# A Perceiver block on eight cores: pairs 2 and 3 absorbed one by one, pairs 0 and 1 loaded and used one at a time

## The chip, the cores and the metric

The kernel runs on all 8 cores of one Trainium2 chip, each with its own program run and its own slice of the work; no core talks to another. The metric is the device time of the slowest core in microseconds (us). A core has TensorE (PE, matrix products, with PEld for its weight loads), VectorE (DVE), ScalarE (ACT), GpSimd (POOL) and SyncE (SP, which issues the DMAs here). Each engine takes its own instructions in the order in which they are written and waits at semaphores for the others.

## The reference, cut to what matters

Three layers on x (4 batches, 64 tokens, width 256): a cross attention to 1024 context tokens with 16 heads of width 64, a self attention with a bias, and a causal attention with a mixture of experts. The change touches the first alone:

```python
def _L0_xattn_ref(x, context, Wq, Wk, Wv, Wo, bo):
    q = (x @ Wq).reshape(B, N, HEADS, DIM_HEAD).transpose(0, 2, 1, 3)
    k = (context @ Wk).reshape(B, M, HEADS, DIM_HEAD).transpose(0, 2, 1, 3)
    v = (context @ Wv).reshape(B, M, HEADS, DIM_HEAD).transpose(0, 2, 1, 3)
    sim = jnp.einsum('bhid,bhjd->bhij', q, k) * scale
    attn = jax.nn.softmax(sim, axis=-1)
    out = jnp.einsum('bhij,bhjd->bhid', attn, v)
    out = out.transpose(0, 2, 1, 3).reshape(B, N, INNER)
    return out @ Wo + bo
x = x + _L0_xattn_ref(_layernorm(x, axis=-1), ctx_1024, ...)
```

## The kernel before

Core c has batch c // 2, with all of its 64 tokens and 1024 context tokens for the cross attention. The 16 heads go in 8 pairs; a pair's 2 x 64 queries fill 128 rows. Keys are never built: the queries are multiplied by the transposed Wk ("absorbed"), so that scores are absorbed queries times the raw context. To keep precision at the fast format, absorbed queries (`qp_hi`, `qp_lo`), context (`ctxT_hi`, `ctxT_lo`) and probabilities (`PT_hi`, `PT_lo`) are split in a rounded part, which ScalarE writes, and the rest, which VectorE writes, and each product is three passes.

For a pair p the steps are:

- `queries(u)` (L377): x times Wq for all pairs of a query unit, on TensorE; ScalarE and VectorE copy one half each into `Qblk` (L717, L864).
- `absorb(u)` (L391): `Qblk` times WkT for the pairs of an absorb unit, into PSUM bank C1, or B0 for unit 1 (L278); `split_query(u)` on ScalarE (L725) and then on VectorE (L877).
- `scores(p, h)` (L407): the products for one context tile of 512 tokens, two tiles a pair, in two PSUM banks of A. For pairs 0 and 1 the first tile is taken in halves of 256 tokens (`first_scores`, L422), as the context comes in; five units of context are split by `split_ctxT` (L731, L871).
- `row_max(p)` on VectorE, `exponentials(p)` on ScalarE, `inverse_sum(p)` (the reciprocal) on VectorE, the product with it on GpSimd (L1105), then `turn(p)`: eight transposes on TensorE, and `turned(p)` on ScalarE and VectorE.

Behind the scores of all eight pairs come the products of probabilities and context (`attend`), the values (`heads_T`) and the output product, then the other two layers. `keep_warm(n, ...)` (L358) is n products of zeros that nothing reads.

The orders are written out by hand, one list for each engine: TensorE from L496, ScalarE from L760, VectorE from L913, GpSimd from L1086. SP's loads are one queue from L310: x; Wq and WkT of pairs 0 and 1; the context's first tile in two halves; its second tile; Wq and WkT of pairs 2 and 3; those of pairs 4 to 7; then all that comes later. The units of the two steps stand in L43 and L44, and a semaphore of a load belongs to a query unit (L167, L168).

Of the kernel before, what the change touches and what calls it, by code (L numbers as in the profile page):

```python
# [5 lines left out]
P = 128  # L6
# [20 lines left out]
def perceiver_block(nc, a, out):  # L27
# [12 lines left out]
    NG = 2  # L40
    RT = NPAIR // NG
    ROWS = RT * 2 * NQ
    QUERY_UNITS = ((0, 1), (2, 3), (4, 5, 6, 7))  # L43
    ABSORB_UNITS = ((0,), (1,), (2, 3), (4, 5), (6, 7))  # L44
    CONTEXT_UNITS = ((0, 0, 1, 0, 256), (0, 1, 2, 0, 256), (0, 0, 2, 256, 512), (1, 0, 1, 0, 512), (1, 1, 2, 0, 512))
    NSET = 2
    NE = a["b2"].shape[0]
# [9 lines left out]
    with ctx:  # L57
        def sem(name):
            return ctx.enter_context(nc.semaphore(name))
# [104 lines left out]

        in_x = sem("in_x")
        in_consts = sem("in_consts")
        in_Wq = [sem(f"in_Wq_{u}") for u in range(3)]  # L167
        in_WkT = [sem(f"in_WkT_{u}") for u in range(3)]  # L168
        in_ctxT = [sem(f"in_ctxT_{i}") for i in range(3)]
        in_ctx = [sem(f"in_ctx_{h}") for h in range(2)]  # L170
        in_vec = sem("in_vec")
# [105 lines left out]

        def absorbed(u):  # L278

            bank = B[:, 0, :] if u == 1 else ABSORBED  # L280
            return bank[:, 0:len(ABSORB_UNITS[u]) * KD * P]

        def absorb_unit(p):
# [22 lines left out]
        def _(sp):  # L306
            def load(dst, src, landed):
                sp.dma_start(dst, src).then_inc(landed, 16)  # L308

            load(xr[:, :], a["x"], in_x)  # L310
            load(Wq[:, 0, :, 0:2 * P], a["Wq"][0][:, :, 0:2 * P], in_Wq[0])
            load(WkT[:, 0:2, :], a["WkT"][0][:, 0:2, :], in_WkT[0])
            for i in range(2):
                w = slice(i * BANK // 2, (i + 1) * BANK // 2)
                load(ctxT_raw[:, 0, :, w], a["ctxT"][0][:, :, w], in_ctxT[i])
            load(ctxT_raw[:, 1, :, :], a["ctxT"][1], in_ctxT[2])
            load(Wq[:, 0, :, 2 * P:4 * P], a["Wq"][0][:, :, 2 * P:4 * P], in_Wq[1])
            load(WkT[:, 2:4, :], a["WkT"][0][:, 2:4, :], in_WkT[1])
            load(Wq[:, 1, :, :], a["Wq"][1], in_Wq[2])
            load(WkT[:, RT:2 * RT, :], a["WkT"][1], in_WkT[2])  # L320
            load(consts[:, :], a["consts"], in_consts)
            for h in range(2):
                load(ctx_raw[:, h * JT // 2:(h + 1) * JT // 2, :], a["ctx"][h], in_ctx[h])
# [31 lines left out]
        def _(pe):  # L355
# [35 lines left out]
            def absorb(u):  # L391

                unit = ABSORB_UNITS[u]
                seen = [unit[0] in q for q in QUERY_UNITS].index(True)
                pe.wait_ge(in_WkT[seen], 16)
                pe.wait_ge(q_a, seen + 1)
                pe.wait_ge(q_v, seen + 1)
                if u > 1:
                    pe.wait_ge(qp_lo_ok, 1 if u == 2 else u)
                for i, p in enumerate(unit):  # L400
                    for k in range(KD):
                        w = slice((i * KD + k) * P, (i * KD + k + 1) * P)
                        last = mm(absorbed(u)[:, w], WkT[:, p, k * P:(k + 1) * P], Qblk[:, p, :, :],  # L403
                                  start=True, stop=True)
                last.then_inc(qp_mm, 1)
# [97 lines left out]
            queries(0)  # L503
            keep_warm(2, B[:, 1, :])
            absorb(0)
            absorb(1)
            keep_warm(3, B[:, 1, :])
            pe.wait_ge(in_ctxT[0], 16)
            keep_warm(2, B[:, 1, :])
            for half in range(2):  # L510
                first_scores(0, half)
                first_scores(1, half)
            scores(0, 1)
            queries(1)
            scores(1, 1)
            absorb(2)
            queries(2)
            for p in range(2, NPAIR):
                scores(p, 0)
                scores(p, 1)  # L520
                if p < 4:
                    absorb(p + 1)
                turn(p - 2)
            attend(0, 0, range(JT))
            turn(NPAIR - 2)
# [183 lines left out]
        def _(act):  # L709
# [21 lines left out]
            def split_ctxT(u):  # L731
                act.wait_ge(in_ctxT[(0, 0, 1, 2, 2)[u]], 16)
                h, k, k_end, w, w_end = CONTEXT_UNITS[u]
                copy(ctxT_hi[:, h, k:k_end, w:w_end], ctxT_raw[:, h, k:k_end, w:w_end]).then_inc(ctxT_hi_ok, 1)
# [28 lines left out]
            split_query(0)  # L763
            split_ctxT(0)
            split_ctxT(1)
            split_query(1)
            split_ctxT(2)
            split_ctxT(3)
            split_ctxT(4)
            queries(1)  # L770
            exponentials(0)
            split_query(2)
            exponentials(1)
            queries(2)
            for p in range(2, NPAIR):
                if p < 4:
                    split_query(p + 1)
                turned(p - 2)
                exponentials(p)
            sums_out(0, 0)  # L780
# [38 lines left out]
        def _(dve):  # L819
# [98 lines left out]
            split_query(0)  # L918
            split_ctxT(0)
            split_ctxT(1)  # L920
            split_query(1)
            split_ctxT(2)
            split_ctxT(3)
            split_ctxT(4)
            row_max(0)
            queries(1)
            split_query(2)
            inverse_sum(0)
            row_max(1)
            queries(2)  # L930
            for p in range(2, NPAIR):
                if p < 4:
                    split_query(p + 1)
                row_max(p)
                inverse_sum(p - 1)
                turned(p - 2)
            inverse_sum(NPAIR - 1)
            turned(NPAIR - 2)
# [272 lines left out]
```

## Time and profile before

| what | us |
|---|---|
| median of 3 runs | 121.9 (121.84 to 122.38) |
| the profiled execution | 121.84 |
| span of its slowest core, core 5 | 119.6 |
| spans of all cores | 116.8 to 119.6 |
| TensorE busy on core 5 | 110.8 (93%) |
| VectorE, ScalarE, GpSimd busy | 49.2, 34.6, 27.3 |

The profile shows one execution, on the slowest core. Times count from the core's first instruction. A row of the timeline gives the start, the time until the last of the group ends, engine, line, operation, what is written and read, and in brackets the idle time of the engine just before with what ended it. Matrix products of fp32 operands are carried out in two passes, so the profile counts twice as many of them as the program issues where neither operand is marked fp32r. Products overlap: the next one starts before the last one's end.

### The profile page before, as it was taken

The numbers are of one execution on the slowest core, as the hardware profiler recorded it, in microseconds if no ns is written. First come the engines' busy times: TensorE is split into PE (matmuls) and PEld (weight loads), VectorE is DVE, ScalarE is ACT, GpSimd is POOL, SyncE is SP. The second block draws the span as 40 slices with busy tenths as digits, with TensorE's granted clock in tenths as the row PEclk, the third lists the DMA queues.
The fourth block names the chain that finished last, engine by engine and source line by source line (L and its number), as shares of the span: only waits on it lengthen the run. The fifth ranks groups of instructions, "written<-read, shape, count | busy, mean of one in ns | idle before, by whom it ended". The sixth has DMA issues, their size and how long they took to land.

```text
span 119.5 us, 2324 instructions; the slowest of 8 cores (116.8 to 119.6 us)
## 1 busy us (share of the span) xinstructions
PE 111.4 (93%) x964; PEld 76.9 (64%) x964; DVE 49.2 (41%) x116; ACT 34.7 (29%) x78; POOL 27.3 (23%) x50
## 2 busy tenths in 40 slices
PE   5998998999999999999999998899999899999950
PEld 1355987889788888888788995547454333455510
DVE  0307456185958763044010003266627775140143
ACT  4017242567467553413202001151015010303000
POOL 6400003719699318000000000400320330000001
PEclk9999999999999999999999999999999999888887
DMA  1769999999700009989799985999989999810000
GB/s 32 147 157 393 370 310 225 210 414 435 248 28 5 0 0 313 304 296 252 302 329 302 296 302 203 324 288 302 302 251 264 308 406 357 324 66 0 0 0 11
DMA packets 5097, 27.10 MB, mean 227 GB/s; under 512 B 832, under 2 KB 2336, under 8 KB 3680
## 3 DMA queue, kind: packets, MB, share of 16 engines
q1 hardware_dynamic: 5088, 26.97, 71.8%
q8 instruction: 7, 0.11, 0.4%
q14 instruction: 2, 0.02, 0.1%
HBM read 26.93 MB, written 0.03 MB: 226 GB/s over the span
## 4 chain that ended last, share of the span: by engine, by line
PE 53%; issue 23%; DVE 7%; DMA 6%; POOL 5%; SPq 1%; ACT 1%; POOLq 1%; DVEq 0%
DMA ctxT_raw<-in_ctxT 6%; PE B L444 5%; PE A L416 5%; PE A L418 5%; PE A L417 5%; PE C L366 4%; PE C L368 4%; PE C L367 4%; PE A L366 3%; PE A L368 2%; PE A L367 2%; PE C L403 2%; PE C L491 2%; POOL rstd L1075 2%; SPq L308 1%
## 5 line engine op out<-in xcount | busy, mean ns | idle before, releaser
L1075 POOL TENSOR_TENSOR rstd<-mv,pw 64x1 f32<-64x1 f32 (+1 forms) x6 | 3.3, 543 | 62.5 <-DVE mv L845 46.6
L361 PE MATMUL B<-warm 128*128 128x512 bf16 x51 | 15.4, 434 | 1.3 <-POOL warm L1086 1.3
L1105 POOL TENSOR_SCALAR X<-X,rowinv 128x1024 f32<-128x1024 f32 x8 | 9.0, 1126 | 23.6 <-DVE rowinv L904 23.6
L898 DVE TENSOR_TENSOR PT_lo<-B,PT_hi 128x512 fp32r<-128x512 f32 x16 | 10.2, 682 | 7.1 <-ACT PT_hi L711 7.1
L888 DVE TENSOR_REDUCE negmax<-A 128x1 f32<-128x1024 f32 x8 | 9.8, 1219 | 5.3 <-PE A L418 5.3
L416 PE MATMUL A<-ctxT_hi,qp_hi 128*128 128x512 f32 x28 | 11.6, 414 | 0.3 <-DVE qp_lo L880 0.3
L418 PE MATMUL A<-ctxT_hi,qp_lo 128*128 128x512 f32 x28 | 11.0, 392 | 0.0
L417 PE MATMUL A<-ctxT_lo,qp_hi 128*128 128x512 f32 x28 | 11.0, 391 | 0.0
L711 ACT ACTIVATE PT_hi<-B 128x512 fp32r<-128x512 f32 x16 | 8.7, 600 | 7.5 <-PE B L444 7.5
L740 ACT ACTIVATE X<-A,negmax 128x1024 f32<-128x1024 f32 x8 | 9.0, 1121 | 4.1 <-DVE negmax L888 4.1
L361 PEld LDWEIGHTS B<-warm 128*128 128x128 bf16 x51 | 4.7, 106 | 7.8 <-issue 3.0
L366 PE MATMUL C<-PT_hi,ctx_hi 128*128 128x512 f32 (+1 forms) x24 | 8.9, 369 | 0.0
L669 PE MATMUL C<-W,hT 128*32 128x256 f32 x128 | 8.8, 437 | 0.0
L444 PE MATMUL B<-consts,X 128*128 128x128 f32 x64 | 8.3, 273 | 0.2 <-POOL X L1105 0.2
L367 PE MATMUL C<-PT_lo,ctx_hi 128*128 128x512 f32 (+1 forms) x24 | 8.5, 354 | 0.0
L368 PE MATMUL C<-PT_hi,ctx_lo 128*128 128x512 f32 (+1 forms) x24 | 8.5, 354 | 0.0
L444 PEld LDWEIGHTS B<-consts,X 128*128 128x128 f32 x64 | 7.3, 140 | 1.3 <-POOL X L1105 0.7
L650 PE MATMUL A<-W,xnT 128*32 128x512 f32 x64 | 7.7, 622 | 0.0
L669 PEld LDWEIGHTS C<-W,hT 128*32 128x32 f32 x128 | 4.5, 124 | 4.2 <-issue 1.0
L416 PEld LDWEIGHTS A<-ctxT_hi,qp_hi 128*128 128x128 f32 x28 | 5.3, 188 | 1.4 <-DVE qp_lo L880 0.5
L1083 POOL TENSOR_TENSOR ctx_lo<-ctx_raw,ctx_hi 128x256 fp32r<-128x256 f32 x8 | 5.9, 734 | 0.7
L418 PEld LDWEIGHTS A<-ctxT_hi,qp_lo 128*128 128x128 f32 x28 | 5.3, 188 | 1.2
(153 smaller groups left out, 172.9 us busy)
## 6 DMA issues: line engine op xcount, KB each, us to landing
W<-in_W SPq DMA_DIRECT2D x8, 2048.0 KB, 17.6
self_w<-in_self_w SPq DMA_DIRECT2D x1, 1536.0 KB, 22.4
ctx_raw<-in_ctx SPq DMA_DIRECT2D x2, 512.0 KB, 12.0
Wv<-in_Wv SPq DMA_DIRECT2D x1, 1024.0 KB, 16.4
Wo<-in_Wo SPq DMA_DIRECT2D x1, 1024.0 KB, 18.2
b1bc<-in_b SPq DMA_DIRECT2D x8, 128.0 KB, 15.5
Wq<-in_Wq SPq DMA_DIRECT2D x2, 256.0 KB, 5.8
WkT<-in_WkT SPq DMA_DIRECT2D x2, 256.0 KB, 7.1
```

The lines of the kernel that those rows point to most:

```text
L361: mm(free, warm[:, 0:P], warm[:, 0:free.shape[1]], start=True, stop=True)
L366: mm(dst, l_hi, r_hi, start=start, stop=False)
L367: mm(dst, l_hi, r_lo, start=False, stop=False)
L368: return mm(dst, l_lo, r_hi, start=False, stop=stop)
L416: mm(dst, qp_hi[:, p, k, :], ctxT_hi[:, h, k, :], start=(k == 0), stop=False)
L417: mm(dst, qp_hi[:, p, k, :], ctxT_lo[:, h, k, :], start=False, stop=False)
L418: last = mm(dst, qp_lo[:, p, k, :], ctxT_hi[:, h, k, :], start=False, stop=(k == KD - 1))
L444: last = nc.tensor.transpose(B[:, b, i * P:(i + 1) * P], X[:, p % XR, j * P:(j + 1) * P], ident)
L669: last = mm(C[e * OWN:(e + 1) * OWN, s, 0:D], hT[:, s, ft, e * OWN:(e + 1) * OWN], W2[s][:, h, e, i, :], start=(ft == 0), stop=(ft == FT - ...
L740: nc.scalar.activation(X[:, p % XR, :], score_banks(p).rearrange("p b n -> p (b n)"), ACT.Exp, bias=negmax[:, p:p + 1], accum_out=rowsum[: ...
L888: nc.vector.tensor_reduce(out=negmax[:, p:p + 1], in_=score_banks(p).rearrange("p b n -> p (b n)"), axis=AX_X, op=ALU.max, negate=True).th ...
L898: nc.vector.tensor_tensor(PT_lo[g][:, w, r, :], B[:, b, :].rearrange("p (j n) -> p j n", n=P), f(PT_hi[g][:, w, r, :]), sub).then_inc(lo_o ...
```

## The change

- The query units become (0), (1), (2, 3), (4 to 7): Wq and WkT of pairs 0 and 1 have loads, semaphores, products and copies of their own. On SP's queue: Wq and WkT of pair 0, the first half of the first context tile, Wq and WkT of pair 1, the second half.
- TensorE takes pair 0's scores on the first half tile before pair 1's queries and absorption; the other three groups of half-tile scores follow. Warming products around them are 2, 2, 2 and 1 instead of 2, 3 and 2.
- Pairs 2 and 3 are absorbed as two units: pair 2 in bank C1, pair 3 in B0. The waits are renumbered (L398 before).
- On VectorE pair 1's row maxima come ahead of the splits of pairs 2 and 3; the reciprocals of pairs 1 and 2 come ahead of the split and the maxima of their round; those of later pairs stay.
- ScalarE's and VectorE's lists follow these orders.

```diff
@@ L43
-    QUERY_UNITS = ((0, 1), (2, 3), (4, 5, 6, 7))
-    ABSORB_UNITS = ((0,), (1,), (2, 3), (4, 5), (6, 7))
+    QUERY_UNITS = ((0,), (1,), (2, 3), (4, 5, 6, 7))
+    ABSORB_UNITS = ((0,), (1,), (2,), (3,), (4, 5), (6, 7))
@@ L280
-            bank = B[:, 0, :] if u == 1 else ABSORBED
+            bank = B[:, 0, :] if u in (1, 3) else ABSORBED
@@ L310, SP
-            load(Wq[:, 0, :, 0:2 * P], a["Wq"][0][:, :, 0:2 * P], in_Wq[0])
-            load(WkT[:, 0:2, :], a["WkT"][0][:, 0:2, :], in_WkT[0])
             for i in range(2):
                 w = slice(i * BANK // 2, (i + 1) * BANK // 2)
+                load(Wq[:, 0, :, i * P:(i + 1) * P], a["Wq"][0][:, :, i * P:(i + 1) * P], in_Wq[i])
+                load(WkT[:, i:i + 1, :], a["WkT"][0][:, i:i + 1, :], in_WkT[i])
                 load(ctxT_raw[:, 0, :, w], a["ctxT"][0][:, :, w], in_ctxT[i])
@@ L398
-                    pe.wait_ge(qp_lo_ok, 1 if u == 2 else u)
+                    pe.wait_ge(qp_lo_ok, u if u > 3 else u - 1)
@@ L503, TensorE
             queries(0)
             keep_warm(2, B[:, 1, :])
             absorb(0)
-            absorb(1)
-            keep_warm(3, B[:, 1, :])
+            keep_warm(2, B[:, 1, :])
             pe.wait_ge(in_ctxT[0], 16)
             keep_warm(2, B[:, 1, :])
-            for half in range(2):
-                first_scores(0, half)
-                first_scores(1, half)
+            first_scores(0, 0)
+            queries(1)
+            keep_warm(1, B[:, 1, :])
+            absorb(1)
+            first_scores(0, 1)
+            first_scores(1, 0)
+            first_scores(1, 1)
             scores(0, 1)
-            queries(1)
+            queries(2)
             scores(1, 1)
             absorb(2)
-            queries(2)
+            absorb(3)
+            queries(3)
             for p in range(2, NPAIR):
                 scores(p, 0)
                 scores(p, 1)
                 if p < 4:
-                    absorb(p + 1)
+                    absorb(p + 2)
                 turn(p - 2)
@@ L925, VectorE
             row_max(0)
-            queries(1)
+            queries(2)
+            row_max(1)
             split_query(2)
             inverse_sum(0)
-            row_max(1)
-            queries(2)
+            split_query(3)
+            queries(3)
             for p in range(2, NPAIR):
                 if p < 4:
-                    split_query(p + 1)
+                    inverse_sum(p - 1)
+                    split_query(p + 2)
                 row_max(p)
-                inverse_sum(p - 1)
+                if p >= 4:
+                    inverse_sum(p - 1)
                 turned(p - 2)
```

The order of TensorE around the first scores, before; L387 are queries, L403 absorption, L361 warming products, L430 to L432 scores on half a tile:

```order
L387 MATMUL C<-xnT,Wq 64x64 x8
L361 MATMUL B<-warm 128x512 x2
L403 MATMUL C<-Qblk,WkT 128x128 x2
L403 MATMUL B<-Qblk,WkT 128x128 x2
L361 MATMUL B<-warm 128x512 x5
L430 MATMUL A<-ctxT_hi,qp_hi 128x256
L431 MATMUL A<-ctxT_hi,qp_lo 128x256
L432 MATMUL A<-ctxT_lo,qp_hi 128x256
```

And after, at the same place:

```order
L387 MATMUL C<-xnT,Wq 64x64 x4
L361 MATMUL B<-warm 128x512 x2
L403 MATMUL C<-Qblk,WkT 128x128 x2
L361 MATMUL B<-warm 128x512 x4
...
L432 MATMUL A<-ctxT_lo,qp_hi 128x256
L387 MATMUL C<-xnT,Wq 64x64 x4
L361 MATMUL B<-warm 128x512
L403 MATMUL B<-Qblk,WkT 128x128 x2
L430 MATMUL A<-ctxT_hi,qp_hi 128x256
```

Pair 1's four products of queries and two of absorption moved from ahead of the first scores to behind the first six of them.

ScalarE's queue at this place, before (Qblk is the copy of queries, qp_hi the split of an absorbed pair, ctxT_hi that of the context: 128x256 twice is the first half tile, 128x2x256 the second half):

```order
L711 ACTIVATE Qblk<-C 64x2x64 [waits q_mm,qblk_zero]
L711 ACTIVATE qp_hi<-C 128x256 [waits qp_mm]
L711 ACTIVATE ctxT_hi<-ctxT_raw 128x256 [waits in_ctxT_0] x2
L711 ACTIVATE qp_hi<-B 128x256 [waits qp_mm]
L711 ACTIVATE ctxT_hi<-ctxT_raw 128x2x256 [waits in_ctxT_1]
L711 ACTIVATE ctxT_hi<-ctxT_raw 128x512 [waits in_ctxT_2] x2
```

And after:

```order
L715 ACTIVATE Qblk<-C 64x64 [waits q_mm,qblk_zero]
L715 ACTIVATE qp_hi<-C 128x256 [waits qp_mm]
L715 ACTIVATE ctxT_hi<-ctxT_raw 128x256 [waits in_ctxT_0] x2
L715 ACTIVATE Qblk<-C 64x64 [waits q_mm]
L715 ACTIVATE ctxT_hi<-ctxT_raw 128x2x256 [waits in_ctxT_1]
L715 ACTIVATE qp_hi<-B 128x256 [waits qp_mm]
L715 ACTIVATE ctxT_hi<-ctxT_raw 128x512 [waits in_ctxT_2] x2
```

A second copy of queries now stands between the first and the second half tile, and pair 1's split has moved behind the second half tile.

VectorE's queue from pair 0's maxima on, before (negmax are maxima, rowinv reciprocals, qp_lo splits of absorbed pairs, 256 columns a pair):

```order
L888 TENSOR_REDUCE negmax<-A 128x1 [waits st_mm]
L867 COPY Qblk<-C 64x2x64 [waits q_mm]
L880 SCALAR_TENSOR_TENSOR qp_lo<-C,qp_hi 128x512 [waits qp_hi_ok]
L904 RECIPROCAL rowinv<-rowsum 128x1 [waits exp_ok]
L888 TENSOR_REDUCE negmax<-A 128x1 [waits st_mm]
L867 COPY Qblk<-C 64x4x64 [waits q_mm]
L880 SCALAR_TENSOR_TENSOR qp_lo<-C,qp_hi 128x512 [waits qp_hi_ok]
L888 TENSOR_REDUCE negmax<-A 128x1 [waits st_mm]
L904 RECIPROCAL rowinv<-rowsum 128x1 [waits exp_ok]
```

And after:

```order
L894 TENSOR_REDUCE negmax<-A 128x1 [waits st_mm]
L873 COPY Qblk<-C 64x2x64 [waits q_mm]
L894 TENSOR_REDUCE negmax<-A 128x1 [waits st_mm]
L886 SCALAR_TENSOR_TENSOR qp_lo<-C,qp_hi 128x256 [waits qp_hi_ok]
L910 RECIPROCAL rowinv<-rowsum 128x1 [waits exp_ok]
L886 SCALAR_TENSOR_TENSOR qp_lo<-B,qp_hi 128x256 [waits qp_hi_ok]
L873 COPY Qblk<-C 64x4x64 [waits q_mm]
L910 RECIPROCAL rowinv<-rowsum 128x1 [waits exp_ok]
L886 SCALAR_TENSOR_TENSOR qp_lo<-C,qp_hi 128x512 [waits qp_hi_ok]
L894 TENSOR_REDUCE negmax<-A 128x1 [waits st_mm]
```

Pair 1's maxima moved ahead of pair 2's split, that split is half as wide, and pair 1's reciprocal moved ahead of the next split and maxima.

## Rows read from the trace of the kernel before

**Rows 1.** The list of cores: span, mean granted TensorE clock.

```profile
core 5: 119.6 us, clock 0.964
```

**Rows 2.** Stretches of core 5: length; busy time (instructions) by engine; clock; DMA share; GB/s.

```profile
core 5: us, PE busy (x) PEld busy (x) DVE busy (x) ACT busy (x) POOL busy (x), PEclk, DMA share, GB/s
10.58:13.53 2.95, 2.95 (x25) 2.95 (x26) 2.51 (x5) 1.64 (x3) 0.00 (x0) 1.00 1.02 217
13.53:19.58 6.05, 5.72 (x70) 4.60 (x68) 2.26 (x5) 2.07 (x4) 0.00 (x0) 1.00 1.03 337
19.58:43.83 24.25, 24.02 (x137) 20.51 (x138) 16.04 (x26) 13.98 (x26) 15.54 (x22) 1.00 0.56 181
...
100.60:117.00 16.40, 14.66 (x172) 7.29 (x164) 4.46 (x11) 2.24 (x4) 0.48 (x1) 0.81 0.24 78
```

**Rows 3.** The chain of waits: start, length, what the end waited for.

```profile
2.63 6.91 DMA ctxT_raw<-in_ctxT
...
9.56 0.43 ACT ctxT_hi L711
...
10.01 0.44 DVE ctxT_lo L874
...
10.58 0.36 PE A L430
```

**Rows 4.** The timeline of VectorE.

```profile
9.26 0.42 DVE L880 SCALAR_TENSOR_TENSOR qp_lo<-C,qp_hi 128x256 fp32r<-128x256 f32 x1 [1.28 <-ACT qp_hi L711]
...
11.10 0.69 DVE L874 TENSOR_TENSOR ctxT_lo<-ctxT_raw,ctxT_hi 128x512 fp32r<-128x512 f32 x1
...
18.84 0.69 DVE L880 SCALAR_TENSOR_TENSOR qp_lo<-C,qp_hi 128x512 fp32r<-128x512 f32 x1 [2.17 <-ACT qp_hi L711]
...
19.52 1.20 DVE L888 TENSOR_REDUCE negmax<-A 128x1 f32<-128x1024 f32 x1
...
28.70 0.69 DVE L880 SCALAR_TENSOR_TENSOR qp_lo<-C,qp_hi 128x512 fp32r<-128x512 f32 x1 [1.46 <-ACT qp_hi L711]
29.30 1.21 DVE L888 TENSOR_REDUCE negmax<-A 128x1 f32<-128x1024 f32 x1
```

**Rows 5.** Stretches of core 5 from 3 us on; the last number is GB/s.

```profile
3.00:5.00 2.00, 2.00 (x7) 0.68 (x6) 0.92 (x3) 0.00 (x0) 1.12 (x5) 1.00 0.79 88
5.00:7.00 2.00, 0.89 (x7) 0.35 (x9) 0.00 (x0) 0.28 (x1) 0.09 (x1) 1.00 0.79 219
7.00:9.50 2.50, 2.49 (x28) 1.73 (x28) 0.54 (x2) 0.66 (x2) 0.00 (x0) 1.00 0.98 317
```

**Rows 6.** DMA landings: WkT issued at 2.0, then ctxT_raw issued at 3.2.

```profile
DMA to landing us min/median/max: 5.4/5.4/5.4
...
DMA to landing us min/median/max: 7.0/7.0/7.0
```

**Rows 7.** The timeline of TensorE ahead of the first scores.

```profile
6.89 0.69 PE L387 MATMUL C<-xnT,Wq 128*64 128x64 f32 x16 [1.11 <-DMA Wq<-in_Wq]
7.51 0.60 PE L361 MATMUL B<-warm 128*128 128x512 bf16 x2
8.12 0.68 PE L403 MATMUL C<-Qblk,WkT 128*128 128x128 f32 x4
8.64 0.61 PE L403 MATMUL B<-Qblk,WkT 128*128 128x128 f32 x4
```

**Rows 8.** The timeline of ScalarE.

```profile
7.68 0.27 ACT L711 ACTIVATE Qblk<-C 64x128 f32<-64x128 f32 x1 [2.12 <-PE C L387]
8.84 0.38 ACT L711 ACTIVATE qp_hi<-C 128x256 fp32r<-128x256 f32 x1 [0.89 <-PE C L403]
...
10.45 0.62 ACT L711 ACTIVATE ctxT_hi<-ctxT_raw 128x512 fp32r<-128x512 f32 x1
```

**Rows 9.** The timeline of TensorE: its two later waits.

```profile
19.58 0.50 PE L416 MATMUL A<-ctxT_hi,qp_hi 128*128 128x512 f32 x1 [0.33 <-DVE qp_lo L880]
...
31.87 1.09 PE L444 MATMUL B<-consts,X 128*128 128x128 f32 x8 [0.23 <-POOL X L1105]
```

**Rows 10.** The timeline of GpSimd.

```profile
30.69 1.12 POOL L1105 TENSOR_SCALAR X<-X,rowinv 128x1024 f32<-128x1024 f32 x1 [1.04 <-DVE rowinv L904]
```

More of the change, by code:

```diff
@@ L166, in perceiver_block @@
         in_consts = sem("in_consts")
-        in_Wq = [sem(f"in_Wq_{u}") for u in range(3)]
-        in_WkT = [sem(f"in_WkT_{u}") for u in range(3)]
+        in_Wq = [sem(f"in_Wq_{u}") for u in range(4)]
+        in_WkT = [sem(f"in_WkT_{u}") for u in range(4)]
         in_ctxT = [sem(f"in_ctxT_{i}") for i in range(3)]
@@ L310, in _ @@
             load(xr[:, :], a["x"], in_x)
-            load(Wq[:, 0, :, 0:2 * P], a["Wq"][0][:, :, 0:2 * P], in_Wq[0])
-            load(WkT[:, 0:2, :], a["WkT"][0][:, 0:2, :], in_WkT[0])
             for i in range(2):
                 w = slice(i * BANK // 2, (i + 1) * BANK // 2)
+                load(Wq[:, 0, :, i * P:(i + 1) * P], a["Wq"][0][:, :, i * P:(i + 1) * P], in_Wq[i])
+                load(WkT[:, i:i + 1, :], a["WkT"][0][:, i:i + 1, :], in_WkT[i])
                 load(ctxT_raw[:, 0, :, w], a["ctxT"][0][:, :, w], in_ctxT[i])
             load(ctxT_raw[:, 1, :, :], a["ctxT"][1], in_ctxT[2])
[L317 to L320, printed above, removed]
+            load(Wq[:, 0, :, 2 * P:4 * P], a["Wq"][0][:, :, 2 * P:4 * P], in_Wq[2])
+            load(WkT[:, 2:4, :], a["WkT"][0][:, 2:4, :], in_WkT[2])
+            load(Wq[:, 1, :, :], a["Wq"][1], in_Wq[3])
+            load(WkT[:, RT:2 * RT, :], a["WkT"][1], in_WkT[3])
             load(consts[:, :], a["consts"], in_consts)
@@ L765, in _ @@
             split_ctxT(1)
+            queries(1)
+            split_ctxT(2)
             split_query(1)
-            split_ctxT(2)
             split_ctxT(3)
             split_ctxT(4)
-            queries(1)
+            queries(2)
             exponentials(0)
             split_query(2)
+            split_query(3)
             exponentials(1)
-            queries(2)
+            queries(3)
             for p in range(2, NPAIR):
                 if p < 4:
-                    split_query(p + 1)
+                    split_query(p + 2)
                 turned(p - 2)
@@ L920, in _ @@
             split_ctxT(1)
+            queries(1)
+            split_ctxT(2)
             split_query(1)
-            split_ctxT(2)
             split_ctxT(3)
@@ L925, in _ @@
             row_max(0)
-            queries(1)
+            queries(2)
+            row_max(1)
             split_query(2)
             inverse_sum(0)
-            row_max(1)
-            queries(2)
+            split_query(3)
+            queries(3)
             for p in range(2, NPAIR):
                 if p < 4:
-                    split_query(p + 1)
+                    inverse_sum(p - 1)
+                    split_query(p + 2)
                 row_max(p)
-                inverse_sum(p - 1)
+                if p >= 4:
+                    inverse_sum(p - 1)
                 turned(p - 2)
```

## The prediction

> **What bounds the kernel now.** First the list of cores: core 5 is the slowest, 119.6 us [rows 1], in an execution that took 121.84 us, so 2.2 us lie around its span. The stretches of that core [rows 2] come next: TensorE is busy for 2.95 of 2.95 us from 10.58, for 5.72 of 6.05 us after it, and for 24.02 of 24.25 us up to 43.83. From its first product of scores at 10.58 us on, TensorE hardly stops, and what follows stands behind it. So three numbers matter: when that first product starts, how much TensorE has to do or to wait for between there and the last scores, and whether a shift of all that reaches the end. The chain of waits says what sets the start [rows 3]: the first half tile of context is issued at 2.63, lands 6.91 us later at 9.54, ScalarE rounds it (0.43), VectorE takes the rest (0.44), and TensorE starts at 10.58, 1.04 us after the landing. The absorbed queries are ready just before that: their low part is written from 9.26 for 0.42 [rows 4]. Both roads arrive almost together.
>
> **The loads.** The change puts pair 0's share of Wq and WkT (128 KiB each) ahead of the first half tile, in place of both pairs' (256 KiB each). The issue of that half tile does not move: it is the fourth DMA before and after. 256 KiB less stand ahead of it. The core moves 219 GB/s from 5 to 7 us and 317 GB/s from 7 to 9.5 us [rows 5], 273 GB/s on average, so 262 kB are 0.96 us; by the one rate it is 1.20, by the other 0.83. I take 0.95: the half tile lands at 8.6. What speaks against a full gain is that the rate was only 88 GB/s from 3 to 5 us [rows 5]: what is slow there may be the first accesses and not the bytes, and then halving the bytes of a transfer saves less. The number of separate runs of memory ahead of the half tile is unchanged too, since pair 0's Wq is 256 runs of half the length. The low bound for the gain is therefore about 0.3. The high bound comes from the place in the order: WkT, the third transfer, now lands 5.4 us after its issue at 2.00, at 7.4 [rows 6], with the same 576 KiB in front of and in it that the half tile will have. If place alone decides, it lands at 7.4, which is 2.1 earlier, and then the queries decide. The Trainium skill, "DMA: Bandwidth & Descriptors", Specifications, gives a fabric ceiling of 435 GB/s; by it the removed bytes would be worth an estimated 0.60 us and the result 0.35 us later than mine; the rows of this stretch show lower rates, and the sum goes by them.
>
> **The road of the queries.** TensorE's 16 passes for both pairs start at 6.89, when Wq has landed, and ScalarE's copy starts 0.79 later [rows 7, 8]. Wq of one pair should land some 0.5 earlier (131 kB at the 273 GB/s), at 6.3; its 8 passes take half as long, so the copy is at 6.9 and done at 7.1; absorbing starts at 7.3 (0.15 after the copy, as now), the high part 0.72 later [rows 7, 8] takes 0.38, the low part 0.42 [rows 4]: 8.85. The context's low part follows on VectorE, so this road alone would allow a start at about 9.4. The context allows 8.6 + 1.04 = 9.63. The first product then starts at **9.63, 0.95 us earlier**.
>
> **What comes back behind the first half tile.** Now four groups of six products (pair 0 and 1, half 0 and 1) run without a gap in 2.95 us [rows 2]; pair 1's queries and absorption lay ahead of them, in the time in which TensorE waited for the context anyway. After the change only pair 0's first group can run. Then come pair 1's queries, one warming product and pair 1's absorption. These are real work on TensorE (0.31, 0.2 and 0.53 us, from 16 passes in 0.61 and 4 absorbing passes in 0.52 [rows 7]). But they aren't the worst. ScalarE's queue is in order, and the copy of pair 1's queries stands in it **ahead of rounding the second half tile**, which landed at 10.2 (issue at 3.2 plus 7.0 [rows 6]); VectorE's queue has the same order. So from the start of the first product: six products 0.74, the eight query passes and their hand-over 0.45, the copy 0.25, rounding 0.62 [rows 8], the rest 0.69 [rows 4], hand-overs 0.19. That is 2.94 us until the second half's first product, with TensorE idle for about 1.1 of it. Three groups of 0.74 follow: 5.2 us in all up to pair 0's second context tile, against 2.95 before. **This costs 2.25 us.** Pair 1's absorption is read by ScalarE after the rounding and by VectorE 0.4 later than the second half tile; pair 1's first group comes only after one of pair 0, 0.74 later, which covers it. The third landing (at 11.4) is rounded from 12.4 on and is ready by 14.4, when the scores that read it are due at 14.8: covered, with 0.4 us to spare. The second half tile's DMA has the same bytes ahead of it and two more issues of 0.6; issued at 4.4 instead of 3.2 it may land at 10.2 as now, and is wanted at 11.3. The two more issues delay all later ones on SP's queue by 1.2 us; those transfers stand in a queue that is full (share of 0.98 and more from 7 us [rows 5]), so this costs nothing.
>
> **What the rest gives.** TensorE has two waits later: 0.33 us at 19.58 for the low part of pairs 2 and 3, and 0.23 at 31.87 for a normalised X [rows 9]. The first: VectorE's low part of both pairs takes 0.69 from 18.84 [rows 4], behind ScalarE's part. Split, pair 2's parts take 0.38 and 0.42 and can begin half an absorption (0.5) earlier, but VectorE now takes pair 1's maximum (1.20 [rows 4]) first. Counted from the start of the absorption: the maximum ends at 1.4, the low part at 1.85, and TensorE comes to the scores at 2.26 (eight passes of absorption at 0.52 for four, 32 of queries at 0.61 for 16 [rows 7]), while a product follows 0.14 behind the low part, at 2.0. The wait goes, with some 0.3 to spare. The second: pair 2's reciprocal stood behind a low part (28.70) and a maximum (29.30), so that GpSimd began only at 30.69 [rows 4, 10]; now it stands ahead of both, and GpSimd, whose earlier normalisation starts sooner too, is done 2 us before TensorE asks. **Together 0.56 us.** Pair 3's absorption uses bank B, which the turning of pair 0 needs later than its readers have it: nothing. Exponentials start earlier; nobody on TensorE waits for them.
>
> **Sum.** -0.95 + 2.25 - 0.56 = **+0.74 us** on core 5: 121.84 becomes 122.6, and against the median of 121.9 also 122.6. From 43.83 to the end I see no transfer that TensorE waits for and no slack, so the delay passes through. The granted clock is 0.81 from 100.6 us to 117.0 on this core [rows 2]; if its fall stays at its time instead of moving with the program, a delay ahead of it costs 0.74 / 0.81 = 0.91.
>
> **Rivals.** (a) Latency, not bytes, sets the first landings: the half tile lands 0.3 earlier instead of 0.95. The time is 123.2, or 123.4 with the clock term. For it: 88 GB/s from 3 to 5 us with transfers queued. Against: 317 GB/s soon after. (b) The other side, not slower: place in the queue decides, the half tile lands at 7.4 and Wq well before 6, and TensorE starts at the floor that the queries set. With Wq landed at 5.8 that is 8.9, 1.7 earlier; the sum is 2.25 - 1.7 - 0.56 = 0.0, so 121.9. It decides when the half tile lands before about 8.0. For it: WkT's landing at 7.4 [rows 6]. Against: Wq itself landed only at 6.75, and half of it cannot be expected a whole microsecond earlier with the rate that low. (c) The change doesn't do what it says: pair 2's low part still comes too late behind the maximum, and the 0.33 us wait stays: 122.9. Its margin is 0.3 us. This is part of the upper range. (d) Something that no row shows makes it faster, for instance shorter waits on the other cores' side of a shared memory; I have no price for it.
>
> **How the numbers follow.** Forecast with (c): 0.52, (a) 0.13, (b) 0.27, (d) 0.08. The range must take in (b) and the likely part of (a): 121.5 to 123.5. A measurement tells about 0.5%, 0.6 us, from no change. The forecast at +0.74 lies just outside that; of its chance I put 0.36 above and 0.16 within. With (a) that makes slower 0.49, with (b) mostly within 0.39, faster 0.12.
>
> **What would show it.** In the profile after: first product of scores at 9.6 (over 10.2 means (a), under 9.1 means (b)); a wait of TensorE for ctxT_lo of 0.7 to 0.9 us some 2 us behind it, and one of 0.2 for pair 1's Qblk copy; the first product for pair 0's second tile at 14.8 against 13.53; no wait for qp_lo near 20.8; no wait for X near 32.5. It would be wrong above all if ScalarE got to the second half tile without waiting, or if TensorE's idle time there were half of what I count.

## The result, and the profile after

| what | before | after |
|---|---|---|
| median, us | 122.07 (8 runs) | 123.19 (8 runs) |
| ratio after / before, 95% interval | | 1.0137 [1.0075, 1.0198] |
| the profiled execution, us | 121.84 | 122.65 |
| span of its slowest core, us | 119.6 (core 5) | 120.5 (core 3) |

By the ratio the changed kernel is 1.4% slower, about 1.7 us (0.9 to 2.4 by the interval), where 0.74 was forecast. The ratio rests on the executions in the fast state, in which no die is held back against the other by a lower clock, while the medians in the table are of all runs and lie only 1.12 us apart; executions above 130 us (one of the changed kernel here) are left out of the counts and means below. The two profiled executions differ by only 0.8, so much of the rest has to be sought in what differs from core to core and from execution to execution. The list of cores of the changed kernel, to be set beside [rows 1]:

```profile
core 0: 119.1 us, clock 1.000
core 1: 120.4 us, clock 0.972
core 2: 119.7 us, clock 0.968
core 3: 120.5 us, clock 0.968
core 4: 117.7 us, clock 0.995
```

Core 3 is the slowest, but core 1 is within 0.1 us of it for another reason, as shown below. First core 3. Its timeline of TensorE, with the start, the length, what is computed, and the idle time ahead of it in brackets:

```profile
5.66 0.45 PE L387 MATMUL C<-xnT,Wq 128*64 128x64 f32 x8
6.04 0.60 PE L361 MATMUL B<-warm 128*128 128x512 bf16 x2
6.92 0.71 PE L403 MATMUL C<-Qblk,WkT 128*128 128x128 f32 x4 [0.27 <-DMA WkT<-in_WkT]
7.47 0.59 PE L361 MATMUL B<-warm 128*128 128x512 bf16 x2
9.14 0.60 PE L361 MATMUL B<-warm 128*128 128x512 bf16 x2 [1.07 <-DMA ctxT_raw<-in_ctxT]
10.14 0.36 PE L430 MATMUL A<-ctxT_hi,qp_hi 128*128 128x256 f32 x1 [0.40 <-DVE ctxT_lo L880]
...
11.01 0.45 PE L387 MATMUL C<-xnT,Wq 128*64 128x64 f32 x8
11.39 0.39 PE L361 MATMUL B<-warm 128*128 128x512 bf16 x1
11.88 0.68 PE L403 MATMUL B<-Qblk,WkT 128*128 128x128 f32 x4
13.12 0.36 PE L430 MATMUL A<-ctxT_hi,qp_hi 128*128 128x256 f32 x1 [0.55 <-DVE ctxT_lo L880]
...
15.34 0.40 PE L416 MATMUL A<-ctxT_hi,qp_hi 128*128 128x512 f32 x1
...
20.99 0.50 PE L416 MATMUL A<-ctxT_hi,qp_hi 128*128 128x512 f32 x1
```

The queries are ready early: their products start at 5.66, where both pairs' started at 6.89 [rows 7]. TensorE then waits for the half tile. The first product of scores starts at 10.14; 9.63 was forecast and before it was 10.58. The second half's first product comes 2.98 us later, pair 0's second tile at 15.34, exactly 5.20 after the first product; before it was 2.95 [rows 2]. At 20.99 pair 2's scores start without the wait for the low part that stood there before [rows 9].

ScalarE and VectorE of core 3 show why the second half is late:

```profile
9.11 0.72 ACT L715 ACTIVATE ctxT_hi<-ctxT_raw 128x256 fp32r<-128x256 f32 x2 [1.06 <-DMA ctxT_raw<-in_ctxT]
11.51 0.22 ACT L715 ACTIVATE Qblk<-C 64x64 f32<-64x64 f32 x1 [1.67 <-PE C L387]
11.63 0.62 ACT L715 ACTIVATE ctxT_hi<-ctxT_raw 128x512 fp32r<-128x512 f32 x1
12.60 0.39 ACT L715 ACTIVATE qp_hi<-B 128x256 fp32r<-128x256 f32 x1 [0.35 <-PE B L403]
```

```profile
12.28 0.69 DVE L880 TENSOR_TENSOR ctxT_lo<-ctxT_raw,ctxT_hi 128x512 fp32r<-128x512 f32 x1 [0.54 <-ACT ctxT_hi L715]
...
19.13 1.23 DVE L894 TENSOR_REDUCE negmax<-A 128x1 f32<-128x1024 f32 x1 [0.65 <-PE A L418]
20.27 0.41 DVE L886 SCALAR_TENSOR_TENSOR qp_lo<-C,qp_hi 128x256 fp32r<-128x256 f32 x1
20.60 0.15 DVE L910 RECIPROCAL rowinv<-rowsum 128x1 f32<-128x1 f32 x1
```

ScalarE stands idle for 1.67 us at the copy of pair 1's queries and rounds the second half tile (11.63) only behind it: this is the order that the forecast priced. On this core the rounding waits for no DMA: the second half tile landed at 11.55, just ahead of the 11.63, so the landing is hidden. VectorE's low part of pair 2 is done at 20.68, 0.31 ahead of the 20.99 at which TensorE comes to it.

The stretches of core 3 (length; busy time and instructions by engine; clock; DMA share; GB/s), for [rows 2]:

```profile
10.14:15.34 5.20, 4.55 (x37) 3.92 (x38) 2.56 (x6) 2.28 (x5) 0.00 (x0) 1.00 1.02 360
15.34:20.99 5.65, 5.65 (x70) 4.60 (x68) 3.65 (x7) 2.84 (x6) 0.14 (x1) 1.00 1.04 298
```

The same work as in the 6.05 us of before takes 5.65, TensorE without a gap: 0.40 gained. All eight cores show this stretch without a wait for `qp_lo`, and the next one, up to the sixth turn, without a wait for X. GpSimd's normalisation of pair 2, its third, which started at 30.69 and let TensorE wait [rows 9, 10], starts at 28.95:

```profile
28.95 1.12 POOL L1115 TENSOR_SCALAR X<-X,rowinv 128x1024 f32<-128x1024 f32 x1 [1.10 <-DVE rowinv L910]
```

Now the other cores. On cores 2, 3, 4 and 7 the stretch from first product to second tile is 5.20 us. On core 0 it is 5.53, on core 6 6.13, on core 5 6.19 and on core 1 7.24; before it was 2.95 on all eight. Core 6's chain of waits up to its first products of the second half (start, length, what):

```profile
4.54 8.89 DMA ctxT_raw<-in_ctxT
...
13.46 0.64 ACT ctxT_hi L715
...
14.12 0.70 DVE ctxT_lo L880
...
14.96 0.36 PE A L430
```

Here the second half tile itself, issued at 4.54, lands at 13.43, and TensorE waits 1.47 us. The forecast let it land at 10.2 and hid it. Core 1's timeline has a third case:

```profile
9.42 0.60 PE L361 MATMUL B<-warm 128*128 128x512 bf16 x2 [1.72 <-DMA ctxT_raw<-in_ctxT]
...
11.33 0.70 PE L387 MATMUL C<-xnT,Wq 128*64 128x64 f32 x8
...
13.68 0.55 PE L430 MATMUL A<-ctxT_hi,qp_hi 128*128 128x256 f32 x1
14.03 0.42 PE L431 MATMUL A<-ctxT_hi,qp_lo 128*128 128x256 f32 x1
14.25 0.42 PE L432 MATMUL A<-ctxT_lo,qp_hi 128*128 128x256 f32 x1
...
17.66 0.57 PE L416 MATMUL A<-ctxT_hi,qp_hi 128*128 128x512 f32 x1
```

and its stretch from 10.42:

```profile
10.42:17.66 7.24, 7.20 (x37) 6.28 (x38) 2.83 (x6) 2.16 (x5) 0.00 (x0) 0.55 1.02 309
```

The granted clock averages 0.55 over this stretch: it is 1.00 up to 11.19 us and 0.50, the 1.2 GHz level, from there to 18.02. Before the fall TensorE had been idle for 1.72 us up to 9.42, then again for 0.39 us, with short work between and behind. Products follow each other by 0.21 us instead of 0.12, so the three groups from 13.68 to 17.66 take 3.98 instead of 2.22.

From the profiled executions of all runs I took two tables, one execution of each kernel. Milestones, mean over the eight cores with the latest core in brackets (us): start of the first scores product, and of pair 0's second tile.

| kernel | first product | second tile |
|---|---|---|
| before | 10.64 (11.19) | 13.59 (14.12) |
| changed | 10.18 (11.05) | 15.92 (17.66) |
| changed, another execution (e7) | 9.81 (10.30) | 15.60 (17.80) |
| first part alone (e2) | 9.82 (10.66) | 15.29 (16.38) |
| second part alone (e1) | 10.68 (11.48) | 13.75 (14.54) |
| orders only, loads as before (e6) | 10.75 (11.64) | 16.02 (17.15) |
| changed, more warming (e3; e8) | 9.98; 10.18 (10.49; 11.85) | 15.43; 15.52 (16.29; 17.05) |
| before, loads split by pair (e4) | 11.44 (12.98) | 14.51 (16.04) |
| before, loads split, long runs (e5) | 10.36 (11.14) | 13.80 (14.44) |

The changed loads are in five of these kernels (changed, e7, e2, e3, e8). Over the five the first product starts at 9.99 on average, 0.65 earlier than before, and the second tile follows 5.56 later, where it followed 2.95 later before. Two of the five have one core each at the 1.2 GHz level in this stretch.

Landings of the context, mean over the eight cores (us):

| kernel | first half tile | second half tile | second tile |
|---|---|---|---|
| before | 9.59 | 10.33 (9.78 to 10.85) | 11.52 |
| changed | 9.14 | 11.79 (10.86 to 13.43) | 13.38 |
| changed loads, mean of five (after, e2, e3, e7, e8) | 8.88 | 11.47 | 13.08 |
| e1, loads as before | 9.52 | 10.34 | 11.58 |
| e6, loads as before | 9.49 | 10.12 | 11.40 |
| e4, split by pair, all ahead of the context | 10.32 | 11.01 | 12.64 |
| e5, split, runs as long as before | 9.13 | 10.42 | 12.11 |

### The profile page after: what moved, and what is told of

The parts are those of the page before. It is cut to its first block, busy times and chain, and to the rows that moved or that the text cites. A ratio compares the mean times of both kernels' runs of the same rounds, so it can differ in the third digit from the quotient of the medians.

```text
span 120.5 us, 2333 instructions; the slowest of 8 cores (117.6 to 120.5 us)
## 1 busy us (share of the span) xinstructions
PE 111.3 (92%) x964; PEld 77.1 (64%) x964; DVE 49.7 (41%) x118; ACT 35.2 (29%) x80; POOL 27.3 (23%) x50
## 4 chain that ended last, share of the span: by engine, by line
PE 57%; issue 23%; DVE 6%; DMA 5%; POOL 4%; SPq 1%; ACT 1%; POOLq 0%; DVEq 0%
PE B L444 6%; PE A L416 6%; DMA ctxT_raw<-in_ctxT 5%; PE A L418 5%; PE A L417 5%; PE C L366 4%; PE C L367 4%; PE C L368 4%; PE A L366 3%; PE A L367 2%; PE A L368 2%; PE C L491 2%; PE C L403 2%; POOL rstd L1085 2%; PE C L387 2%
## 5 line engine op out<-in xcount | busy, mean ns | idle before, releaser
L361 PE MATMUL B<-warm 128*128 128x512 bf16 x51 | 14.9, 417 | 2.4 <-POOL warm L1096 1.3
L904 DVE TENSOR_TENSOR PT_lo<-B,PT_hi 128x512 fp32r<-128x512 f32 x16 | 10.2, 681 | 6.9 <-ACT PT_hi L715 6.9
L361 PEld LDWEIGHTS B<-warm 128*128 128x128 bf16 x51 | 4.7, 105 | 8.8 <-issue 3.0
```

The lines of the kernel that those rows point to most:

```text
L361: mm(free, warm[:, 0:P], warm[:, 0:free.shape[1]], start=True, stop=True)
L904: nc.vector.tensor_tensor(PT_lo[g][:, w, r, :], B[:, b, :].rearrange("p (j n) -> p j n", n=P), f(PT_hi[g][:, w, r, :]), sub).then_inc(lo_o ...
```

## The experiments

**One part at a time (e1, e2).** e1 keeps the loads and the first two pairs of before and takes the second part of the change; e2 is the reverse. The core of e1:

```diff
-    ABSORB_UNITS = ((0,), (1,), (2, 3), (4, 5), (6, 7))
+    ABSORB_UNITS = ((0,), (1,), (2,), (3,), (4, 5), (6, 7))
...
-            split_query(2)
-            inverse_sum(0)
             row_max(1)
+            split_query(2)
+            inverse_sum(0)
+            split_query(3)
             queries(2)
             for p in range(2, NPAIR):
                 if p < 4:
-                    split_query(p + 1)
+                    inverse_sum(p - 1)
+                    split_query(p + 2)
                 row_max(p)
-                inverse_sum(p - 1)
+                if p >= 4:
+                    inverse_sum(p - 1)
```

> The kernel before with the change's second part alone: pairs 2 and 3 absorbed as two units, pair 1's maxima and the reciprocals of pairs 1 and 2 moved ahead on VectorE, ScalarE's order to match; loads, queries and the first scores stay as before. In the trace after, an undisturbed core takes 5.65 us from pair 0's second context tile to pair 2's scores (6.05 before) and 22.7 from there to the sixth turn (23.2 before). Theory: this part is a gain of 0.9 us, not the 0.56 forecast, wherever it stands; expected ratio to the kernel before 0.993, no wait of TensorE for qp_lo near 19.2 and none for X near 31. Rival: the gain exists only because the first part is late and gives the other engines time; then the waits stay, and the ratio is 1.000.

> The change's first part alone: loads, queries, absorption and scores of pairs 0 and 1 one at a time; pairs 2 and 3 absorbed together, maxima and reciprocals in the old order. Theory: the first part alone is the loss, 1.7 + 0.9 = 2.6 us, ratio 1.021. Rival: the two parts hinder each other (the split absorption or the early maxima cost something behind a late start), and the first part alone costs no more than both, ratio 1.014 or less.

Measured: e1 121.73 us, ratio 0.9946 [0.9901, 0.999]; e2 125.01 us, ratio 1.0183 [1.0111, 1.0256], both against 122.75 for the kernel before on that chip. The second part gains 0.7 us (0.1 to 1.2), though the interval almost reaches no change, so the rival, that the gain exists only behind a late first part, is out. The first part costs 2.2 us (1.4 to 3.1). Their sum, +1.3%, is near the whole change's +1.4%: within these intervals nothing shows that the parts disturb each other, though e2's rival, 1.014 or less, lies inside its interval and isn't excluded by the time. The forecast had 1.30 for the first part and -0.56 for the second, so by the middles of the intervals the miss is almost all in the first. In e1 TensorE comes to pair 2's scores straight from the queries, with no wait on any of the eight cores, nor one for X; in e2 both waits, 0.33 and 0.23 [rows 9], are still there on all eight. On its core 6 TensorE had waited 1.87 us for the low part of the second half tile. TensorE's timelines of e1 (core 3) and e2 (core 6):

```profile
19.11 1.15 PE L387 MATMUL C<-xnT,Wq 128*64 128x64 f32 x32
20.20 0.50 PE L416 MATMUL A<-ctxT_hi,qp_hi 128*128 128x512 f32 x1
```

```profile
14.07 0.36 PE L430 MATMUL A<-ctxT_hi,qp_hi 128*128 128x256 f32 x1 [1.87 <-DVE ctxT_lo L878]
...
22.51 0.50 PE L416 MATMUL A<-ctxT_hi,qp_hi 128*128 128x512 f32 x1 [0.33 <-DVE qp_lo L884]
```

**The clock (e3, and e8 the same again).** The changed kernel with more products of zeros in its waits:

```diff
             absorb(0)
-            keep_warm(2, B[:, 1, :])
+            keep_warm(5, B[:, 1, :])
             pe.wait_ge(in_ctxT[0], 16)
-            keep_warm(2, B[:, 1, :])
+            keep_warm(3, B[:, 1, :])
             first_scores(0, 0)
             queries(1)
-            keep_warm(1, B[:, 1, :])
+            keep_warm(2, B[:, 1, :])
             absorb(1)
+            keep_warm(2, B[:, 1, :])
             first_scores(0, 1)
```

> The changed kernel with seven more warming products (of zeros, read by nobody) in TensorE's idle time: three more ahead of the wait for the first half tile, one more behind it, one more ahead of pair 1's absorption and two ahead of the second half's scores. In the profile after one core (core 1) ran from 11.2 to 18.0 us at a granted clock of 0.50 after a wait of 1.72 us, and reached pair 0's second tile 7.2 us behind its first scores against 5.2 on cores 2, 3, 4 and 7. Theory A: TensorE's idle time at 7 to 13 us lets the clock fall on some core in most executions, and that core is the slowest; filled, no core shows 0.50 behind 8 us, and the ratio to the kernel before falls from 1.014 to about 1.004. Theory B: the fall is rare and doesn't set the median; the ratio stays at 1.014, or rises by the 0.2 us that the products cost where the half tile lands early.

> The changed kernel with seven more warming products, as before, now beside the changed kernel itself. Theory A: the fall of the clock to half early on sets the slowest core in a part of the executions; without it the ratio is 0.5% below the changed kernel's, 1.008 to 1.009. Theory B: other cores are as slow without any fall, because their second half tile lands late; then the ratio is that of the changed kernel within 0.2%.

> The changed kernel once more, on the chip of the kernels beside it. Ratio 1.014 to the kernel before; in about half of its executions one core has a mean clock 0.014 below what the late stretch explains (0.983 to 0.986, or 0.95), and is among the slowest.

Measured, as medians of all runs: e3 123.6 us beside 122.75 for the kernel before; e8 123.32 and the changed kernel again (e7) 123.43, both beside 123.06 for the kernel before on their chip. So the changed kernel is only 0.3% above the kernel before there, where 1.4% was expected, but the latter's runs spread from 121.17 to 125.28. None of the three has a ratio with an interval. The early falls to the 1.2 GHz level are gone: the profiled executions of e3 and e8 have none. Of the other executions only each core's mean clock is known. A short early fall leaves it at 0.975 to 0.988, or below 0.96 where the late stretch of 0.81 comes on top; a fall as long as core 1's leaves 0.972 and can't be told from that stretch. By this mark no core shows one in e3 (5 executions) or e8 (8), while the changed kernel has such a core in 5 of 7 and e7 in 3 of 5. The falls are not the change's alone: by the same mark 11 of 32 executions of the kernel before have one, and the traces show them in e4 (core 0, from 9.48 us) and e6 (cores 2 and 4, from 8.46 and 8.88 us). In e7 it is core 4, from its second half's first product to its second tile:

```profile
14.09:17.80 3.71, 3.71 (x18) 3.71 (x19) 1.60 (x3) 1.15 (x2) 0.00 (x0) 0.54 1.02 317
```

The latest core's second tile comes at 16.29 and 17.05 instead of 17.66 and 17.80. So the falls are real, and cost 1.5 us (this core: 3.71 in place of 2.22) to 2.0 us (core 1 above: 7.24 in place of 5.20) on the core that has one. Where no core has the late stretch of 0.81, that core sets the time: in e7's profiled execution it took 120.3 us and the next slowest 118.9. But removing the falls leaves other cores as slow: the slowest core averages 121.3 us in e3 and 120.9 in e8, against 120.9 in the changed kernel and 121.1 in e7. Theory B of e8, the same time within 0.2%, fits the medians; e3's 0.7% over the kernel before lies between its two theories. As the main cause of the miss the clock is unlikely; that it costs some tenths of a microsecond these times can't exclude.

**The loads (e4, e5, e6).** e4 is the kernel before with its two weight transfers issued as four, each for one pair, all ahead of the context. e5 also issues four, but cut so that each run of memory is as long as before. e6 is the changed kernel with the loads of before.

```diff
e4:
+            for i in range(2):
+                load(Wq[:, 0, :, i * P:(i + 1) * P], a["Wq"][0][:, :, i * P:(i + 1) * P], in_Wq[0])
+            for i in range(2):
+                load(WkT[:, i:i + 1, :], a["WkT"][0][:, i:i + 1, :], in_WkT[0])
e5:
+            for k in range(KD):
+                load(Wq[:, 0, k, 0:2 * P], a["Wq"][0][:, k, 0:2 * P], in_Wq[0])
+            for i in range(2):
+                load(WkT[i * NQ:(i + 1) * NQ, 0:2, :], a["WkT"][0][i * NQ:(i + 1) * NQ, 0:2, :], in_WkT[0])
e6:
+            load(Wq[:, 0, :, 0:2 * P], a["Wq"][0][:, :, 0:2 * P], in_Wq[0])
+            load(WkT[:, 0:2, :], a["WkT"][0][:, 0:2, :], in_WkT[0])
```

> The kernel before with nothing changed but the size of its first loads: Wq and WkT of pairs 0 and 1 are two transfers each, one for a pair, all four ahead of the context as before. The bytes ahead of each half tile are those of before, the transfers two more, Wq's runs 512 bytes instead of 1024. Theory of bytes (the forecast's): both half tiles land as before (on average over the cores 9.6 and 10.3 us), ratio 1.000. Theory of transfers (each costs something of its own, by its issue or its first access): they land 0.5 to 1.2 us later, TensorE's first scores with them, and the ratio is 1.004 to 1.010.

> As the kernel with split loads: the kernel before with its first loads of Wq and WkT in two transfers each, four in all ahead of the context, but cut so that the runs of memory stay as long and as many as before (Wq by its two tiles of rows, WkT by partitions). The split by pairs moved both half tiles' landings 0.7 us later (10.3 and 11.0 on average over the cores, 9.6 and 10.3 before) and gave 1.0064. If the number of transfers costs that, here too: 10.3 and 11.0, ratio 1.006. If the shorter and more numerous runs cost it: 9.6 and 10.3, ratio 1.000.

> The changed kernel with the old loads: Wq and WkT of pairs 0 and 1 are one transfer each, ahead of both half tiles; all orders on TensorE, ScalarE and VectorE are the changed ones. Theory: the new loads as a whole bring nothing, since what the first half tile gains (0.45 us) the second half tile loses by its late landing. Then TensorE starts its first scores at 10.6, as before the change, comes to pair 0's second tile 5.2 later at 15.8 on most cores (15.9 on average over the cores of the changed kernel), and the ratio to the kernel before is 1.012, within 0.3% of the changed kernel. Rival: the new loads are worth the 0.45 us of their start; ratio 1.017.

Measured: e4 123.14 us, ratio 1.0064 [1.0025, 1.0103]; e5 122.49 and e6 123.12, beside 123.06 for the kernel before on their chip, whose runs spread from 121.17 to 125.28. e4 fits its theory of transfers (1.004 to 1.010). In time e5 and e6 are inconclusive; their traces, one execution each, say more. For the noise of such a mean over eight cores: the kernels with the loads of before (before, e1, e6) differ among each other by 0.22 us in the second half tile and 0.18 in the second tile. e4 and e5 have four transfers each, the same bytes and the same place in the queue. e4's second half tile lands 0.68 us late (11.01 against 10.33), e5's is within 0.1 (10.42). So for the half tile it isn't the two more issues, which the forecast priced at nothing. For the second tile it is not so clear: e5 lands it 0.59 us later than before (12.11 against 11.52) without shorter runs, and e4 1.12 later. The forecast's "costs nothing" for all later transfers is therefore not borne out there. What e4 has and e5 lacks is in the pages' lines on packets, of e4 and then of e5 (5097 and 2336 before):

```profile
DMA packets 5513, 27.10 MB, mean 226 GB/s; under 512 B 864, under 2 KB 2880, under 8 KB 4096
```

```profile
DMA packets 5129, 27.10 MB, mean 225 GB/s; under 512 B 864, under 2 KB 2368, under 8 KB 3712
```

Cut by pair, 384 runs of 1 to 2 KiB have become 768 of 512 bytes to 1 KiB, at the moment when nothing else lands; cut the other way they stay as long as they were. (e5's cut also gives each transfer of WkT 64 partitions in place of 128; that is not separated.) On the profiled core of e4, core 4, TensorE waits 1.18 us for WkT in front of its first absorption:

```profile
9.04 0.71 PE L405 MATMUL C<-Qblk,WkT 128*128 128x128 f32 x4 [1.18 <-DMA WkT<-in_WkT]
```

This line alone doesn't set e4 apart, since core 4 of the kernel before waits 1.5 us at that place. The landings do.

The Trainium skill, "DMA: Bandwidth & Descriptors", Specifications, puts the smallest transfer for the full rate at 512 bytes; by that the new runs would be just long enough. The traces of e4 and e5 do not agree: with the shorter, more numerous runs the second half tile landed 0.59 us later. Whether length or number is the cost these two do not tell apart.

e6 has the landings of before and the wait for the second half is 0.55 us on all eight cores, with 5.27 us from first product to second tile on average. TensorE's timeline of its core 0:

```profile
10.63 0.35 PE L430 MATMUL A<-ctxT_hi,qp_hi 128*128 128x256 f32 x1 [0.39 <-DVE ctxT_lo L880]
...
13.62 0.36 PE L430 MATMUL A<-ctxT_hi,qp_hi 128*128 128x256 f32 x1 [0.55 <-DVE ctxT_lo L880]
...
15.85 0.40 PE L416 MATMUL A<-ctxT_hi,qp_hi 128*128 128x512 f32 x1
```

So the orders alone cost 2.3 us there, with the landings of before. The new loads, which were to pay for them, bring the second tile only 0.1 us earlier than e6's in the profiled changed kernel, 0.4 in e7 and 0.7 in e2 (15.92, 15.60 and 15.29 against 16.02), 0.47 as the mean of the five. The latest core is later with them (17.66 against 17.15) in the changed kernel. Between e4 (11.01) and the five kernels with the changed loads (11.47) lies another 0.5 us for the second half tile, which now has pair 1's weights between it and the first half tile, where in e4 it follows directly; this was not taken apart. No run has the new order of loads with runs as long as before, which would test it.

## Why the prediction was wrong, step by step

- **The start ("9.63, 0.95 us earlier").** Too good; this term was mis-sized. The start was 0.44 earlier between the two profiled cores, 0.46 on the mean of cores in that execution, 0.46 to 0.83 in the four others, 0.65 as the mean of the five. The half tile landed 0.45 and 0.71 earlier, and TensorE followed 1.04 to 1.09 behind it on every core of the changed kernel, as forecast. So the miss is in the landing, which was worked out from bytes at a rate; rival (a) gave 0.3 for the case that bytes don't set it, and the truth is between.
- **The order ("costs 2.25 us").** Right, by its mechanism and its size: 5.20 or 5.21 us on four cores, 5.27 as a mean in e6. The copy of pair 1's queries ahead of the rounding is what the traces show. Two sizes inside it were off without changing the sum: the wait for `ctxT_lo` was 0.55, with 0.7 to 0.9 forecast, and TensorE was idle for 0.65 of the 5.20 us, with about 1.1 forecast.
- **"It may land at 10.2 as now ... costs nothing".** This step failed: a term put at nothing. The half tile landed at 11.79 on the mean core and at 13.43 on the last. ScalarE needs it at 11.63 on core 3. Where it comes later, the lateness is on the path: the waits are 0.86, 1.47 and 1.52 us on cores 0, 6 and 5 instead of 0.55. With core 1's fall of the clock, which the forecast did not have either, this makes the stretch up to the second tile 5.74 us on the mean core, and 5.56 over the five executions, instead of 5.20. The sentence looked at bytes ahead and at issues. Of the 1.14 us by which the half tile is late over the five, e4 has 0.68 with the same short runs and the old order, and e5 0.09 without the short runs; the rest stays open.
- **The second part ("together 0.56").** Right in its mechanism, too small in size: both waits went, on every core, and e1 gained 0.7 us (0.1% to 1%). In the profiles the second tile to pair 2's scores is 0.40 shorter (6.05 to 5.65), the rest up to the sixth turn 0.51 (23.22 to 22.71 on the mean core), 0.91 together and the same in e1. The two waits are 0.56 of it; where the other 0.35 comes from stays open. Rival (c) is out by the margin of 0.3 that was worked out.
- **The sum with the measured terms.** -0.65 + 2.61 (5.56 less 2.95) - 0.91 = +1.05 us on a mean core, where 0.74 was forecast. The start is short by 0.30, the stretch behind it longer by 0.36, and the second part gives back 0.35 more, so the forecast came nearer than two of its terms deserved. The spans are near that: cores whose mean clock stays at 0.989 or above took 117.2 us before (21 executions, beside e1) and 118.2 after, those with the late stretch of 0.81 alone 119.6 and 120.5, so a typical core lost 0.8 to 1.0; in e7, against the kernel before on its own chip (11 executions), the same two groups lost 0.8 and 0.7.
- **From the typical core to the slowest.** The sum was made for core 5 and taken for the metric, which is the slowest of eight. The landings do spread more: before, all cores landed their second half tile within 1.07 us, after, within 2.57. But the recorded spans do not show that this makes up the rest. The slowest core averages 120.6 us in 32 executions of the kernel before on two other chips, and 120.9 in the changed kernel, 121.1 in e7. The ratio's 1.7 us has an interval that begins at 0.9 and so holds the 1.05; what lies between 1.05 and 1.7, if anything, is open.
- **Rivals.** (b), not slower, is out: its condition was a half tile at 7.4, and it landed at 9.14. On one core of one execution it did land there, at 7.46 (e2, core 3), and still TensorE started at 9.50 and not at the 8.9 of (b), because VectorE wrote the queries' low part only from 8.60; the 9.4 that the forecast gave for the road of the queries was the better floor. VectorE's and TensorE's rows of that core:

```profile
8.60 0.42 DVE L884 SCALAR_TENSOR_TENSOR qp_lo<-C,qp_hi 128x256 fp32r<-128x256 f32 x1 [1.28 <-ACT qp_hi L714]
```

```profile
9.50 0.36 PE L430 MATMUL A<-ctxT_hi,qp_hi 128*128 128x256 f32 x1 [0.49 <-DVE ctxT_lo L878]
```

Rival (a)'s 123.2 is the measured median, but by luck: the start gained more than its 0.3, and neither the late half tile nor the larger second part was in its sum. Its figure with the clock term should have been 1.39 / 0.81 = 1.7, so 123.6, not 123.4. The forecast's own clock term (0.91 in place of 0.74) fits the profiled pair (0.8 to 0.9) and is too small to be told from it. Its condition, that the fall to 0.81 stays at its time, held between those two (100.6 and 100.5 us), but in e2, e3 and e8 the fall came at 101.5 to 103.1.

The gain of the first part was to come from TensorE's idle time ahead of the context. What was traded for it was work that had been free there (pair 1's queries and absorption) and now stands between two halves that had followed each other without a gap.

## What to carry to other kernels

Work that fills a wait costs nothing; before moving it behind the wait, count what it stands in front of on every in-order queue, the copying engine's above all. When a first load is cut in parts, try the dimension that keeps its runs of memory long (e5 against e4), and look at the landing of each later transfer too, on all cores: one that is hidden on one core is on the path of another. Compare the terms of a forecast one by one with the traces, since a total can come near by errors that cancel.

## What the runs showed of the hardware that was not expected

- Halving the runs at the start of the program (384 of 1 to 2 KiB to 768 of 512 bytes to 1 KiB, same bytes) went with a second half tile 0.59 us later and a second tile 0.53 later between e5 and e4, one execution each. Two more issues without shorter runs (e5 against before) moved the half tile by 0.09 and the second tile by 0.59.
- The landing of one transfer differed from core to core by 2.57 us in one execution of the changed kernel (10.86 to 13.43), by 1.7 to 3.2 us in the four others with its loads, and by 1.07 before.
- One core of eight was at the 1.2 GHz level from 11.19 to 18.02 us while the others stayed at 2.4 GHz. It had been idle for 1.72 us at 7.7 to 9.4 us, and it stayed at the lower level although TensorE was busy for 7.20 of 7.24 us. With more products of zeros in the waits the mark of such a fall was in none of 13 executions; without them it was in 8 of 12 of the changed kernel (with e7).
- In the last stretch of the changed kernel cores of one die differ. Cores 1 and 3:

```profile
100.50:117.00 16.50, 15.58 (x212) 7.55 (x200) 6.27 (x18) 2.18 (x4) 0.00 (x0) 1.00 0.47 187
```

```profile
100.50:117.00 16.50, 15.70 (x180) 7.60 (x172) 4.37 (x12) 2.25 (x4) 0.00 (x0) 0.81 0.33 113
```

The granted clock is 1.00 on cores 0 and 1 and 0.81 on cores 2 and 3. The Trainium skill, "TensorE: Matmul & The Clock Gate", Part 1, describes a current limiter that takes a whole die to 13/16 of the clock once three of its cores run dense products. The 0.81 is that figure; that it holds for two cores of the die and not for the other two is what this trace shows otherwise. In all ten profiled executions the stretch of 0.81 stands on both cores of a pair (0 and 1, 2 and 3, 4 and 5, 6 and 7) or on neither, and in five of them (after, e3, e4, e5, e6) a die has one pair with it and one without.
